# Third feed-forward: the search for the largest weights moved between expert steps, and routing in batches of four tiles

### What does this kernel compute?

```python
logits = x @ gate_w.T
probs = jax.nn.softmax(logits.astype(jnp.float32), axis=1)
vals, idx = jax.lax.top_k(probs, TOP_K)
vals = vals / vals.sum(axis=1, keepdims=True)
rw = jnp.zeros_like(probs).at[jnp.arange(bs)[:, None], idx].set(vals)
ir = x @ u.T * jax.nn.silu(x @ g.T)
ir3 = ir.reshape(bs, NUM_EXPERTS, EXPERT_W)
out = jnp.einsum('bew,be,hew->bh', ir3[:, :T_D], rw[:, :T_D], d3[:, :T_D])
mask_c = jax.lax.top_k(rw[:, T_D:].sum(axis=0), T_D)[1]
cols = mask_c + T_D
_, mask_r_t = jax.lax.top_k(rw[:, cols].T, MAXNNZ)      # MAXNNZ = 128
mask_r = mask_r_t.T
gathered = ir3[mask_r, cols[None, :], :]
scale = rw[mask_r, cols[None, :]]
contrib = jnp.einsum('jiw,hiw->jih', gathered, d3[:, cols]) * scale[:, :, None]
out = out.at[mask_r].add(contrib)
```

### What does the change do?

`route` becomes four functions that are called inside a larger block. VectorE handles four tiles at a time with statistics one batch ahead, ScalarE copies the turned rows straight to `XT`, and PSUM banks alternate. In the third feed-forward all blocks become one. The expert loop is unrolled to 32 steps: 16 for experts 0 to 7, then 16 for experts 8 to 15. Each of the first 15 steps also holds one digit of the search, and step 16 cuts the weights by its result. The weights are split into three bfloat16 parts, so that the product that spreads them is in bfloat16. Each step from the fifth on makes one output tile of the steps before, and adds it to `X`; a tile gets two such additions.

```diff
+        ROUTE = "bn mv var rstd xn xT xt lg lgs"
+        PAIRS = TILES // 2
+
+        def route_dve(dve, S, XN, LG, slots):
+
+            def normalise(q):
+                dve.wait_ge(S["rstd"], q + 1)
+                for t in range(4 * q, 4 * q + 4):
+                    if t >= slots and t % 2 == 0:
+                        dve.wait_ge(S["xT"], (t - slots) // 2 + 1)
+                    dve.tensor_scalar(XN[:, t % slots, :], X[:, t, :], MV[:, t, 0:1], RS[:, t:t + 1], ALU.subtract, ALU.mult).then_inc(S["xn"], 1)
+
+            def keep(q):
+                dve.wait_ge(S["lg"], 2 * q + 2)
+                dve.tensor_copy(LG[:, 4 * q:4 * q + 4, :], ps[:, 2 + q % 2, 0:4 * E2].rearrange("p (k e) -> p k e", k=4)).then_inc(S["lgs"], 1)
+
+            for q in range(4):
+                for t in range(4 * q, 4 * q + 4):
+                    dve.bn_stats(ST[:, t, :], X[:, t, :]).then_inc(S["bn"], 1)
+                dve.wait_ge(S["bn"], 4 * q + 4)
+                for t in range(4 * q, 4 * q + 4):
+                    dve.bn_aggr(MV[:, t, :], ST[:, t, :]).then_inc(S["mv"], 1)
+                dve.wait_ge(S["mv"], 4 * q + 4)
+                dve.tensor_scalar(VR[:, 4 * q:4 * q + 4], MV[:, 4 * q:4 * q + 4, 1:2].rearrange("p t a -> p (t a)"), EPS, None, ALU.add).then_inc(S["var"], 1)
+                if q:
+                    normalise(q - 1)
+                if q >= 2:
+                    keep(q - 2)
+            normalise(3)
+            keep(2)
+            keep(3)
+
+        def route_pool(pool, S):
+            for q in range(4):
+                pool.wait_ge(S["var"], q + 1)
+                pool.tensor_tensor(RS[:, 4 * q:4 * q + 4], VR[:, 4 * q:4 * q + 4], mhalf[:, 0:1].to_broadcast([P, 4]), ALU.pow).then_inc(S["rstd"], 1)
+
+        def route_act(act, S, XT):
+            for j in range(PAIRS):
+                act.wait_ge(S["xT"], j + 1)
+                act.activation(XT[:, :, 2 * j:2 * j + 2, :], ps[:, j % 2, :].rearrange("p (c k s) -> p c k s", c=KC, k=2), ACT.Copy).then_inc(S["xt"], 1)
+
+        def route_pe(pe, S, XN, XT, gw, slots):
+            def turn(j):
+                pe.wait_ge(S["xn"], 2 * j + 2)
+                if j >= 2:
+                    pe.wait_ge(S["xt"], j - 1)
+                for c in range(KC):
+                    for k in range(2):
+                        t = pe.transpose(ps[:, j % 2, (2 * c + k) * P:(2 * c + k + 1) * P], XN[:, (2 * j + k) % slots, c * P:(c + 1) * P], ident)
+                t.then_inc(S["xT"], 1)
+
+            def logits(j):
+                pe.wait_ge(S["xt"], j + 1)
+                if j >= 4 and j % 2 == 0:
+                    pe.wait_ge(S["lgs"], j // 2 - 1)
+                for k in range(2):
+                    o = (2 * (j % 2) + k) * E2
+                    for c in range(KC):
+                        t = pe.matmul(ps[:, 2 + j // 2 % 2, o:o + E2], XT[:, c, 2 * j + k, :], gw[:, c * E2:(c + 1) * E2], start=(c == 0), stop=(c == KC - 1))
+                t.then_inc(S["lg"], 1)
+
+            pe.wait_ge(S["w"], 16)
+            turn(0)
+            for j in range(PAIRS):
+                if j + 1 < PAIRS:
+                    turn(j + 1)
+                logits(j)
...
-                    for n, t in (("w2gate", gw), ("w2g", wg), ("w2u", wu), ("w2d", wd)):
-                        sp.dma_start(t, ins[n]).then_inc(S["w"], 16)
-                        sp.wait_ge(S["w"], 16)
-            route(2, S, XT, LG, gw)
-            with nc.Block() as block:
+                    sp.dma_start(gw, ins["w2gate"]).then_inc(S["w"], 16)
+                    for n, t in (("w2g", wg), ("w2u", wu), ("w2d", wd)):
+                        sp.dma_start(t, ins[n]).then_inc(S["wb"], 16)
+                    sp.dma_start(sel, ins["sel3"]).then_inc(S["ws"], 16)
+
+                @block.gpsimd
+                def _(pool):
+                    route_pool(pool, S)
+
                 @block.scalar
                 def _(act):
+                    route_act(act, S, XT)
...
+                    def silu(n):
+                        act.wait_ge(S["g"], n + 1)
+                        if n >= 2:
+                            act.wait_ge(S["ir"], n - 1)
+                        act.activation(SG[:, n % 2, :], ps[:, 3 * (n % 2), :], ACT.Silu).then_inc(S["sil"], 1)
+
+                    def late(c):
+                        act.wait_ge(S["rtb"], c + 1)
+                        act.activation(RT3[1][:, c * GN:(c + 1) * GN], psb[0:N3, 7 * 1024:7 * 1024 + GN], ACT.Copy).then_inc(S["rtbs"], 1)
+
+                    silu(0)
+                    for c in range(4):
+                        act.wait_ge(S["rt"], c + 1)
+                        o = (6 + c % 2) * 1024
+                        act.activation(RT3[0][:, c * GN:(c + 1) * GN], psb[0:N3, o:o + GN], ACT.Copy).then_inc(S["rts"], 1)
+                    for n in range(STEPS):
+                        if n + 1 < STEPS:
+                            silu(n + 1)
+                        if n >= 16 and n % 4 == 0:
+                            late(n // 4 - 4)
+
+                @block.tensor
+                def _(pe):
+                    route_pe(pe, S, XN, XT, gw, 8)
+
+                    def gate_up(n):
+                        h, i, b = n // 16, n // 4 % 4, n % 4
+                        z = 3 * (n % 2)
+                        x = [XT[:, c, GT * i:GT * i + GT, :].rearrange("p t s -> p (t s)") for c in range(KC)]
+                        if n >= 2:
+                            pe.wait_ge(S["ir"], n - 1)
+                        f = (4 * h + b) * P
+                        for j, (wt, sig) in enumerate(((wg, S["g"]), (wu, S["u"]))):
+                            for c in range(KC):
+                                t = pe.matmul(ps[:, z + j, :], wt[:, c * 1024 + f:c * 1024 + f + P], x[c], start=(c == 0), stop=(c == KC - 1))
+                            t.then_inc(sig, 1)
+
+                    def weights(n):
+                        h, i, b = n // 16, n // 4 % 4, n % 4
+                        pe.wait_ge(S["rtbs" if h else "rts"], i + 1)
+                        pe.matmul(ps[:, 3 * (n % 2) + 2, :], SEL[:, b * P:(b + 1) * P], RT3[h][:, i * GN:(i + 1) * GN], start=True, stop=True).then_inc(S["rb"], 1)
+
+                    def output(n):
+                        a, k = divmod(n, 4)
+                        h = a // 4
+                        pe.wait_ge(S["ir"], 4 * a + 4)
+                        if n:
+                            pe.wait_ge(S["xo"], n)
+                        for b in range(4):
+                            t = pe.matmul(ps[:, 6, 0:D], IR[:, a % 2, b, k * P:(k + 1) * P], wd[:, (4 * h + b) * D:(4 * h + b + 1) * D], start=(b == 0), stop=(b == 3))
+                        t.then_inc(S["o"], 1)
+
+                    def turned(c, h, bank, sig):
+                        for k in range(4):
+                            o = bank * 1024 + k * P
+                            t = pe.transpose(psb[0:N3, o:o + P], sp3[h][:, 4 * c + k, :, :].rearrange("p k e -> p (k e)"), idb)
+                        t.then_inc(sig, 1)
+
+                    pe.wait_ge(S["wb"], 48)
+                    pe.wait_ge(S["lgs"], 4)
+                    gate_up(0)
+                    pe.wait_ge(S["rw"], 1)
+                    for c in range(4):
+                        if c >= 2:
+                            pe.wait_ge(S["rts"], c - 1)
+                        turned(c, 0, 6 + c % 2, S["rt"])
+                    pe.wait_ge(S["vt"], 1)
+                    pe.wait_ge(S["rts"], 4)
+                    pe.transpose(ps[:, 7, 0:P], m, ident).then_inc(S["vts"], 1)
+                    for n in range(STEPS):
+                        if n + 1 < STEPS:
+                            gate_up(n + 1)
+                        if n < DIGITS:
+                            pe.wait_ge(S["cnt"], n + 1)
+                            pe.matmul(ps[:, 7, 0:3], group, cnt[:, 0:3], start=True, stop=True).then_inc(S["gs"], 1)
+                        elif n == DIGITS:
+                            pe.wait_ge(S["cnt"], DIGITS + 1)
+                            pe.matmul(ps[:, 7, 0:1], group, cnt[:, 0:1], start=True, stop=True)
+                            pe.matmul(ps[:, 7, 1:2], below, cnt[:, 1:2], start=True, stop=True).then_inc(S["gs"], 1)
+                        if n == 16:
+                            pe.wait_ge(S["vm"], 1)
+                            pe.transpose(ps[:, 7, P:2 * P], V, ident).then_inc(S["vmt"], 1)
+                            output(n - 4)
+                            pe.wait_ge(S["rwb"], 1)
+                        if n >= 16 and n % 4 == 0:
+                            if n > 16:
+                                pe.wait_ge(S["rtbs"], n // 4 - 4)
+                            turned(n // 4 - 4, 1, 7, S["rtb"])
+                        weights(n)
+                        if n >= 4 and n != 16:
+                            output(n - 4)
+                    for n in range(STEPS - 4, STEPS):
+                        output(n)
...
+                    route_dve(dve, S, XN, LG, 8)
```

(230 more changed lines are left out.)

### What does the profiler show before the change?

The page is one execution under the profiler, slowest core; times in us unless marked ns, Lnnn a source line. Parts: engine busy times, 40 slices in busy tenths (PEclk is TensorE's granted clock), DMA queues, the critical chain, the costliest instruction groups (busy, mean ns, idle before and its releaser), DMA issues. The chain is left out here.

```text
span 2414.1 us, 32886 instructions
## 1 busy us (share of the span) xinstructions
PE 1882.3 (78%) x11340; PEld 1250.9 (52%) x11357; DVE 1327.4 (55%) x2736; ACT 728.0 (30%) x2752; POOL 764.0 (32%) x768
## 2 busy tenths in 40 slices
PE   6989989858999533334999999994299979995495
PEld 4653333337777411113888888873144446664373
DVE  5758999951555477773444455434522225554534
ACT  5752212202555211111333333331000015552240
POOL 4644554430333300000455555540000003331245
PEclk9999999976999755555999999995599988996697
DMA  5000000021000100003000000001000000002253
GB/s 202 2 1 0 0 0 0 0 85 38 1 1 1 39 0 0 0 0 122 1 1 1 1 1 1 2 1 53 0 0 0 0 21 1 1 1 117 85 142 118
DMA packets 20697, 63.10 MB, mean 26 GB/s; under 512 B 4688, under 2 KB 13072, under 8 KB 18224
## 3 DMA queue, kind: packets, MB, share of 16 engines
q1 hardware_dynamic: 16192, 49.36, 5.7%
q0 software_dynamic: 4368, 11.93, 2.0%
HBM read 50.90 MB, written 10.35 MB: 25 GB/s over the span
## 5 line engine op out<-in xcount | busy, mean ns | idle before, releaser
L559 ACT ACTIVATE prb<-ps,nmx 128x128 f32<-128x128 f32 x1024 | 361.7, 377 | 102.2 <-DVE nmx L518 101.8
L553 POOL TENSOR_TENSOR prb<-prb,rden 128x512 f32<-128x512 f32 x256 | 266.0, 1039 | 350.8 <-DVE rden L523 350.8
L1245 POOL TENSOR_TENSOR arena<-arena 96x256 f32<-96x256 f32 x256 | 180.8, 726 | 211.8 <-DVE arena L1269 211.1
L559 ACT ACTIVATION_READ_ACCUMULATOR prb<-ps,nmx 128x1 f32 x1024 | 222.3, 217 | 0.0
L527 DVE COPY prT<-ps 128x512 f32<-128x512 f32 x192 | 130.5, 680 | 123.8 <-PE ps L573 122.4
L518 DVE TENSOR_REDUCE nmx<-ps 128x4 f32<-128x512 f32 x256 | 170.9, 679 | 35.1 <-PE ps L1086 33.9
L1268 DVE TENSOR_TENSOR arena<-ps,C 96x512 f32<-96x512 f32 x128 | 87.3, 682 | 162.6 <-PE ps L1351 162.6
L846 PE MATMUL ps<-arena 128*128 128x512 f32 x256 | 132.5, 642 | 26.0 <-DVE X L964 22.1
L846 PE MATMUL ps<-arena,xnT 128*128 128x512 f32 x256 | 131.6, 638 | 14.5 <-DVE X L964 10.7
L573 PE MATMUL ps<-C,prb 128*128 128x128 f32 x768 | 123.5, 284 | 23.3 <-POOL prb L553 12.1
L1351 PE MATMUL ps<-xnT,arena 128*96 128x128 f32 x1024 | 122.8, 276 | 0.5 <-ACT xnT L1298 0.5
(11 more groups left out here) (330 smaller groups left out, 3607.3 us busy)
## 6 DMA issues: line engine op xcount, KB each, us to landing
y_rows<-prb SPq DMA_DIRECT2D x47, 128.0 KB, 1.7
arena<-in_ctx_pairs SPq DMA_DIRECT2D x4, 1024.0 KB, 7.9
arena<-in_w3gu SPq DMA_DIRECT2D x1, 4096.0 KB, 13.3
X<-in_x SPq DMA_DIRECT2D x1, 2048.0 KB, 9.9
arena<-in_w0r SPq DMA_DIRECT2D x1, 2048.0 KB, 15.5
arena<-in_w0e SPq DMA_DIRECT2D x1, 2048.0 KB, 20.2
arena<-in_w1o SPq DMA_DIRECT2D x1, 2048.0 KB, 13.8
arena<-in_w1q SPq DMA_DIRECT2D x1, 2048.0 KB, 24.4
```

What stands on the lines that cost most here:

```text
L553: pool.tensor_tensor(PR[k % 2][:, heads(b), :], PR[k % 2][:, heads(b), :], cols(rden[:, heads(b)], P), ALU.mult).then_inc(S["nrm"], 1)
L559: t = act.activation(PR[k % 2][:, h, :], ps[:, b, (h % 4) * P:(h % 4 + 1) * P], ACT.Exp, bias=nmx[:, h:h + 1], accum_out=sums[:, h:h + 1])
L1245: pool.tensor_tensor(qr[:, u, f, :, :], qc[:, u, f, :, :], qs[:, u, 1 - f, :, :], ALU.add).then_inc(S["qs"], 1)
```

### How long did it take before?

| | us |
|---|---|
| median of 3 runs (2419.74 to 2424.28) | 2420.42 |
| the profiled execution, its own time | 2415.86 |
| its span in the profile | 2414.1 |
| third feed-forward: routing, from 1641.6 to 1681.3 | 39.7 |
| third feed-forward: choice, search and turning, to 1752.2 | 70.9 |
| third feed-forward: experts, to 1965.2 | 213.0 |
| fourth feed-forward: routing, from 2195.6 to 2234.5 | 38.9 |

### What was expected?

The prediction took one engine after the other as the bound, with the search a serial VectorE chain before a TensorE stage. Its terms, 54 + 14 + 16 + 15 = 99 us off 2420.4, gave 2321 us, range 2306 to 2340.

### Faster or slower?

Faster: a run takes 4.4% less time than it did.

The changed kernel took 2311.24 us (median of 4 runs, 2309.46 to 2312.87) against 2420.08 us for the kernel before (median of 4 runs, 2415.89 to 2424.28): ratio 0.9558, 95% interval 0.9547 to 0.957, or 108.8 us less. The forecast was 2321, range 2306 to 2340.

A forecast was written before the change was run, and what follows sets the result against it.

The forecast's parts named there:

- 54 of the search stage's 70 us: Third feed-forward's search stage: a serial VectorE chain with TensorE nearly idle, of which about 54 us can be hidden.
- what was to stay: Search stage: some 8 us for the two largest logits; splitting and turning the weights and the first count may add 8.
- a step at 5.9 us: Expert step: gate and up 3.70, bfloat16 weight product about 0.3, quarter output block 1.76, plus the count product: near 5.9 us.
- the 4.5 that were forecast: Expert step: VectorE needs about 4.5 us, so TensorE stays the limit.
- The forecast of about 25 us for that product: Expert stage: weight product from 1.12 us in float32 to about 0.3 in bfloat16, about 25 us saved over 32 steps.
- the counts, the stall at step 16, late weights and the longer tail: Expert stage: these give back about 11 of the weight product's about 25 us, leaving 14 saved net.
- TensorE's 21 us plus a lead of 6: Routing: batches bring the third feed-forward's 41 us near TensorE's 21 us of work plus a lead of 6.
- 16 us for routing and border: Third feed-forward: batched routing, with merged blocks starting 4 us earlier, saves 16 us.
- the fourth 15: Last feed-forward: routing, which took 39 us, saves 15 us.
- the four: The summed savings: search stage 54, expert stage 14, third feed-forward's routing 16, last feed-forward's routing 15; 99 us in all.
- The way to a slower kernel: 32 interleaved steps: TensorE stays at half clock, some 184 us more of products, near 2505 us; chance of slower 0.03.

### Why was the prediction right?

The main cause is that a serial chain of small VectorE work went under TensorE's products. The search of 15 digits had a stage of its own, in which TensorE waited at half clock (granted 0.50). With the 15 digits put back in front of the expert steps, and all else of the change kept, the kernel took 2351.13 us instead of 2311.24; with the digits left out altogether it took 2310.48, 0.8 less, which is within the spread of the runs. So the search costs next to nothing where it is now, and moving it is worth 40 to 42.5 us of the 109.

The other parts are smaller. With the product that spreads the weights (the spread product) in float32 again the kernel took 26 to 28 us more, of which 23.4 are the product and about 3 a lower clock. The batched routing put alone into the kernel before saved 25. By the traces the shorter waits at the two borders, from the last operation of the layer ahead to the first statistics, give 8.5, and the unrolled digits 7.6. These parts are no closed sum: 6 to 8 us more of the search stage and the earlier start of the expert steps come on top, and the interleaved steps give some back.

Point by point:

- The prediction let 54 of the search stage's 70 us go. The stage went from 70.9 to 15.0 us, 55.9 less, and what stayed is what was to stay: 8.2 us up to the end of the choice of the two largest logits, and 6.8 of splitting, turning and the first count. Moving the digits accounts for 40 to 42.5 by the run above. Another 7.6 come from unrolling the loop (a digit took 2.80 us in front without the loop, 3.31 in it), which the prediction counted inside its 54 without naming it. The other 6 to 8 lie, by the traces, in what followed the digits there (ranking the rows at the threshold, cutting the weights and turning them), and no run shows that alone.
- The prediction put a step at 5.9 us, with TensorE as the limit. A step with a digit takes 5.79, without idle time on TensorE; VectorE is busy 3.5 us in it, less than the 4.5 that were forecast. With the spread product in float32 again the step grew to 6.52, 23.4 us for 32 steps. The forecast of about 25 us for that product holds.
- The prediction let the counts, the stall at step 16, late weights and the longer tail take back about 11 of these 25, so that the expert stage would save 14. It saved 15.9 (213.0 to 197.0), but that is partly luck, because two things that the prediction missed partly cancel. The first step's gate and up products used to open the expert stage; now they run during the choice, and the second step's are mostly done when the stage begins. By the traces that is worth about 7.4 us (an estimate: the first spread product starts 3.2 us into the stage instead of 7.0, with one step's products of 3.6 us more behind it). With 23.4 and 7.4 saved, about 15 were given back and not 11. What was given back was not measured item by item.
- The prediction put the routing at TensorE's 21 us plus a lead of 6. Both routings took 25.7 us, where they took 39.7 and 39.0. In the kernel before with the batched routing alone the time fell from 2415.45 to 2390.37 us, by 25, so this part needs nothing else of the change.
- The prediction gave the third feed-forward 16 us for routing and border, 4 of them for the border, and the fourth 15 without a price for its border. The waits before the first statistics fell from 6.38 to 2.66 us, 3.7, and from 7.05 to 2.24, 4.8; with the routing that is 17.7 and 18.1. With the batched routing alone these waits stayed at 6.44 and 6.95 us, so the batches do not shorten them, and the merged blocks are what is left.
- So no term was far off: the four came out 1.9, 1.9, 1.7 and 3.1 us better than forecast, the sum 107.6 in place of 99, and the time 2311 in place of 2321.
- The way to a slower kernel, half clock through the interleaved steps, did not come: the granted clock of the expert stage was 0.99, and 1.00 from 1705 to 1773 us, in the steps with digits in which TensorE has no gap.

On why the spread product became cheaper, the Trainium skill, page "FP8 and Floating Point Precision", section "TensorE Precision Notes", says that true float32 takes four passes through the array. The trace agrees in kind: 1.05 us in float32 against 0.31 in bfloat16, a factor of 3.4, for the same 512 columns.

### What carries over to other kernels?

A serial chain of short dependent operations that holds up a stage can be worth more as filler in that stage's steps than made faster (here 40 us against 7.6 for unrolling it): find a part of the work that does not need its result (here experts 0 to 7), and put one link into each step whose limiting engine is another one. Check it by the sum of one step: the limiting engine's products must last longer than the other engine's own work plus the link (here 5.79 us against 3.53). In a stage that one engine fills without gaps, a product's saving times the number of steps gives most of the gain, and it can be read from one step of the timeline (here 0.73 us times 32, 23.4 of the 26 to 28 us measured). Work that needs nothing from the choice ahead, such as the first gate and up products here, can start during it.

### What was not expected of the hardware?

TensorE's clock fell after waits of 2.15 us and less. At step 16 the cut of the second half's weights leaves TensorE idle three times, 2.15, 0.68 and 0.84 us, with small products between them (timeline of the changed kernel):

```profile
1775.85 1.89 PE L1934 MATMUL ps<-arena 128*128 128x256 f32 x8
1779.89 0.39 PE L1940 MATMUL ps<-arena 128*24 128x128 bf16 x4 [2.15 <-DVE arena L1993]
1780.96 0.39 PE L1925 MATMUL ps<-arena 24*128 24x512 bf16 x1 [0.68 <-ACT arena L1893]
1782.19 5.40 PE L1919 MATMUL ps<-arena 128*128 128x512 f32 x8 [0.84 <-DVE arena L2056]
1787.52 0.39 PE L1925 MATMUL ps<-arena 24*128 24x512 bf16 x1
```

The next gate and up product took 5.40 us instead of 3.60, and the window over it was granted 0.68 in the mean:

```profile
1782.20:1787.50 5.30, 5.30 (x8) 2.01 (x8) 0.53 (x1) 0.60 (x1) 0.00 (x0) 0.68 0.00 0
```

So a stall of 3.7 us cost another 1.8 in clock. The price differs from run to run for the same three waits: that product took 5.40 us with the digits in front, 6.75 with the digits left out and 6.69 with the spread product in float32. With the spread product in float32 two products of the first steps, each behind a wait of 0.85 us, took 5.40 as well, while the same wait left the changed kernel's at 3.70. Why it falls in one run and not in the other stays open. The Trainium skill, page "TensorE: Matmul & The Clock Gate", section "Part 1: The HAM clock gate", describes a clock gate with two states, 1.2 and 2.4 GHz (and a third that comes only with three busy cores on a die; one core ran here). By that, 0.68 is a mean of a stretch at 1.2 GHz and one at 2.4 GHz. The trace agrees: a product that takes 5.40 us instead of 3.60 has a mean clock of 0.67, and the other windows show 0.50 in the search and 1.00 in the steps.
